# Projections moved into an attention's first steps, parted loads, and norms applied by ScalarE, in a one-core decoder kernel

## The chip, the cores and the metric

One core of a Trainium2 chip runs the whole program in one launch. A time is the device time of that core in microseconds (us); lower is better.

## The reference, cut to what matters

Six stages follow each other, each `x = layernorm(x + stage(x))`, on 32 sequences of 128 tokens of 128 numbers. Those that the change touches:

```
x = LN(x + attn(x @ Wq.T, x @ Wk.T, x @ Wv.T))            # 16 heads of 8; k and v are the same for all heads
x = LN(x + causal_attn(x @ Wq.T, ctx @ Wk.T, ctx @ Wv.T) @ Wo.T)
x = LN(x + ffn(x));  x = LN(x + latent_attn(x))           # not touched but for the first one's closing norm
qh, kh, vh = LN(x@wq)*g+b, LN(ctx@wk)*g+b, LN(ctx@wv)*g+b # "linear" attention: relu, sums over tokens
x = LN(x + LN(linear(qh, kh, vh) @ dense_w + dense_b)*g+b)
x = LN(x + sum_e gate[b, e] * expert_e(x))                # 4 experts: q, k, v = x@W.T + b, attention, MLP
```

## The kernel before

X keeps the stream in SBUF as 128 tokens x 32 sequences x 128. A program works on groups of G=4 sequences (128x512), NG=8 groups. It is a list of blocks, one function each; at a block's end all engines meet, and inside a block each engine runs its own list in written order and waits on semaphores. `pipeline` and `written_out` run a step function over k=0..n-1 with later phases of earlier groups beside it, the first as a hardware loop, the second with every step in the program.

**project** (L836 on) takes a group through: norm of x where it is still owed (DVE statistics `ln_stats` L797 to L809, POOL's power `rstd_on` L827, DVE `ln_apply` L820), POOL copies of x (L856) or of the turned x, PE transposes (L875), ACT's copy out of PSUM, then PE's q (L898), k (L880), v (L883) products, and ACT's (for v with a bias DVE's, L950) evacuations to QT, KT, V. A context group comes by DMA (L842). It is called six times: twice at the start and once for each expert; each time `attention` follows.

**attention** works on 32 items (a sequence with its 16 heads each; 192 in the six attentions) in a pipeline of ten phases: DVE rounds q and k (L541, "hi"), POOL makes the rest (L347), SP loads both into `stack` (L330, L331), PE makes scores (L395, causal masks L390), DVE takes their maximum (L515), PE turns it (L432), POOL casts it into blocks (L366), PE makes logits (L411), ACT takes the exponential (L474), PE mixes (L454). In the steps that fill this pipeline, PE multiplies constants (`keep_up`, L382, 42 and then 6 at a time).

**preset_stacks** writes the zeros and the rows of -1 that `stack` and `blocks` need: memsets by DVE and POOL, one DMA (L293). It runs once at the start and again behind `wide_attention`, which uses the space. The load block ahead of the first has SP's six loads (L2129 to L2134) and 110 semaphore increments by POOL (L2140).

**normalize** ends the second and the last stage; **project_linear** makes q, k, v of the linear attention with two norms: 4 tiles of x, and 12 tiles of products in PSUM (bn statistics L797, apply L820), then gamma by POOL (L1566) and beta by DVE (L1618). **linear_attention** follows, in which ACT evacuates at L1736. **gates** (L1817 on) picks experts from x; it stands between the first expert's project and its attention.

## Time and profile before

| | us |
|---|---|
| median of 3 runs (lowest, highest) | 3239.57 (3238.45, 3252.93) |
| profiled execution, its own time | 3241.18 |
| its span | 3239.3 |
| PE busy | 2602.2 |
| DVE busy | 2213.7 |
| POOL busy | 1828.5 |
| ACT busy | 1563.7 |

Busy times are sums over a span in which stages have different limits, so they are read stage by stage: a row of the windows view gives the busy time of every engine between two times of the span.

### The profile page before, as it was taken

What the parts mean: (1) busy time and instruction counts of PE and PEld (TensorE: products, weight loads), DVE (VectorE), ACT (ScalarE), POOL (GpSimd) and SP (SyncE); (2) the same over time, 40 slices, a digit from 0 to 9 for tenths busy, and PEclk for the clock granted to TensorE, in tenths of its full rate; (3) what the DMA queues carried; (4) which work ended last, traced back from release to release, by engine and by line L of the source; (5) the groups of instructions that cost most, each with busy time, mean ns of one, the idle gap of its engine ahead of it and who ended that gap; (6) DMA issues with size and microseconds to landing.
All of it is one profiled execution on the core that took longest, in us unless ns stands there. A gap on an engine that the chain in (4) does not pass through costs nothing. (4 is left out here: it accounts for less than half of the span.)

```text
span 3239.3 us, 72427 instructions
## 1 busy us (share of the span) xinstructions
PE 2602.2 (80%) x22340; PEld 1773.7 (55%) x22340; DVE 2213.7 (68%) x5592; ACT 1563.7 (48%) x3062; POOL 1828.5 (56%) x2159
## 2 busy tenths in 40 slices
PE   5889968999789998778996354797789779868973
PEld 3555645667556665436774332465456446545652
DVE  1774667777567775566776977587667848685877
ACT  2664546777247774225663001374257327524741
POOL 2764646666146663169884533475466537554754
PEclk9999989999999999899997677899899889989997
DMA  3222200000000000000000000120022012101300
GB/s 127 85 70 68 72 32 1 0 0 0 1 1 0 0 0 1 16 0 1 0 0 18 10 0 16 59 94 12 18 88 74 0 46 96 39 0 63 99 3 26
DMA packets 98573, 100.21 MB, mean 31 GB/s; under 512 B 10144, under 2 KB 94432, under 8 KB 97760
## 3 DMA queue, kind: packets, MB, share of 16 engines
q1 hardware_dynamic: 98400, 98.04, 9.2%
q8 instruction: 92, 1.51, 0.2%
q14 instruction: 81, 0.66, 0.1%
HBM read 17.06 MB, written 2.10 MB: 6 GB/s over the span
## 5 line engine op out<-in xcount | busy, mean ns | idle before, releaser
L515 DVE TENSOR_REDUCE small<-banks 128x8 f32<-128x1024 f32 x384 | 465.6, 1218 | 194.4 <-PE banks L395 192.3
L366 POOL CAST blocks<-stack 32x512 fp32r<-32x512 f32 x768 | 474.7, 618 | 89.1 <-PE banks L411 32.9
L474 ACT ACTIVATE ring<-banks 128x1024 f32<-128x1024 f32 x384 | 393.3, 1024 | 183.1 <-PE banks L411 175.4
L827 POOL TENSOR_TENSOR small<-small,C 128x4 f32<-128x4 f32 (+1 forms) x144 | 175.2, 1218 | 396.8 <-DVE small L809 396.8
L411 PE MATMUL banks<-blocks,stack 128*128 128x512 f32 x768 | 307.5, 478 | 22.7 <-ACT ring L474 11.3
L1142 ACT ACTIVATE arena<-banks,arena 128x128 f32<-128x128 f32 x512 | 191.7, 461 | 129.2 <-DVE arena L1219 129.2
L454 PE MATMUL banks<-ring 128*32 128x128 f32 x6144 | 211.0, 279 | 3.2 <-ACT ring L488 1.4
L347 POOL TENSOR_TENSOR arena<-arena,ring 128x256 f32<-128x256 f32 x192 | 140.1, 737 | 117.1 <-PE banks L411 59.2
L1031 PE MATMUL banks<-W,arena 128*128 128x512 f32 x384 | 203.5, 613 | 2.6 <-ACT arena L1177 2.6
L454 PEld LDWEIGHTS banks<-ring 128*32 128x32 f32 x6144 | 159.1, 111 | 74.4 <-issue 43.0
L1019 POOL TENSOR_TENSOR arena<-arena,C 128x16 f32<-128x16 f32 x64 | 185.9, 2905 | 12.8 <-DVE arena L1245 12.4
L411 PEld LDWEIGHTS banks<-blocks,stack 128*128 128x128 f32 x768 | 126.6, 196 | 75.3 <-ACT ring L474 65.3
L1042 PEld LDWEIGHTS banks<-arena 128*128 128x128 f32 x1024 | 124.7, 192 | 69.6 <-ACT arena L1168 55.6
L395 PE MATMUL banks<-stack 32*128 32x128 f32 x3072 | 131.4, 288 | 39.1 <-DMA stack<-arena 21.3
L1198 DVE TENSOR_TENSOR arena<-banks,arena 128x512 f32<-128x512 f32 x128 | 88.5, 691 | 104.9 <-ACT arena L1135 104.9
L1956 ACT ACTIVATE arena<-banks,W 128x512 f32<-128x512 f32 x128 | 87.9, 687 | 147.3 <-PE banks L1938 146.9
L395 PEld LDWEIGHTS banks<-stack 32*128 32x128 f32 x3072 | 104.5, 190 | 89.1 <-issue 56.7
L1042 PE MATMUL banks<-arena 128*128 128x65 f32 x1024 | 141.9, 282 | 10.8 <-ACT arena L1168 9.4
L483 ACT ACTIVATE small<-banks 32x128 f32<-32x128 f32 x192 | 50.8, 265 | 204.2 <-POOL blocks L366 148.0
L727 DVE TENSOR_REDUCE mx<-banks 128x4 f32<-128x512 f32 x128 | 88.0, 688 | 79.0 <-PE banks L650 79.0
L1929 PE MATMUL banks<-W,arena 128*128 128x128 f32 x1024 | 135.3, 296 | 6.5 <-ACT arena L1956 6.5
L1011 POOL TENSOR_TENSOR arena<-arena 128x512 f32<-128x512 f32 x64 | 83.6, 1307 | 98.4 <-DVE arena L1203 92.8
(263 smaller groups left out, 6758.4 us busy)
## 6 DMA issues: line engine op xcount, KB each, us to landing
stack<-ring SPq DMA_DIRECT2D x384, 128.0 KB, 2.1
stack<-arena SPq DMA_DIRECT2D x192, 128.0 KB, 2.1
W<-experts SPq DMA_DIRECT2D x4, 1220.0 KB, 5.4
W<-weights SPq DMA_DIRECT2D x1, 4422.0 KB, 16.3
ring<-ctx_t SPq DMA_DIRECT2D x16, 256.0 KB, 2.8
blocks<-small SPq DMA_DIRECT2D x192, 16.0 KB
out<-X SPq DMA_DIRECT2D x8, 256.0 KB, 2.3
C<-consts SPq DMA_DIRECT2D x1, 643.0 KB, 4.4
```

Source lines behind the costliest of these rows:

```text
L347: pool.tensor_tensor(part, part, m.SHI[:, t.slot, which], ALU.subtract).then_inc(s.lo_ready.sem, 1)
L366: pool.tensor_copy(m.QB[rows, t.par, :, j, :], m.Qd[rows, t.slot, :, t.half].bitcast(F32)).then_inc(s.blocked.sem, 1)
L395: last = pe.matmul(m.ps[j][:, r * S:(r + 1) * S], m.Qd[rows, t.slot, r, t.half], m.Kd[rows, t.slot, r, t.half], start=not causal, stop=Tru ...
L411: last = pe.matmul(m.ps[4 + a][:, :], m.Kd[:, t.slot, 2 * u + a, t.half], m.QB[:, t.par, 2 * u + a].rearrange("p j s -> p (j s)"), start=n ...
L454: last = pe.matmul(m.ps[6][32 * j:32 * j + 32, r * S:(r + 1) * S], m.VS[:, r * HU + j, :], m.PTS[:, (2 * t.at + r // 2) % 3, r % 2, j * S: ...
L474: act.activation(m.PTS[:, (2 * t.at + u) % 3], m.banks[:, 4:6, :], ACT.Exp, scale=scale).then_inc(s.exped.sem, 1)
L515: dve.tensor_reduce(m.mxs[:, t.par, 2 * u:2 * u + 2, :], m.banks[:, 2 * u:2 * u + 2, :].rearrange("p j (r s) -> p j r s", r=NU), AXX, ALU. ...
L827: pool.tensor_tensor(m.rv[:, p, 0:n], m.ve[:, p, 0:n], m.c("minus_half")[:, 0:n], ALU.pow).then_inc(s.rstd.sem, 1)
L1019: pool.tensor_tensor(fields.RN[:, 1 - p, :], fields.SS.rearrange("p i h -> p (i h)"), m.c("minus_half")[:, 0:2 * LH], ALU.pow).then_inc(s. ...
L1031: pe.matmul(m.ps[bank][:, :], fields.HT[:, q, :], wqkv[:, at * LH * LD:(at + 1) * LH * LD], start=True, stop=True).then_inc(done.sem, 1)
L1042: last = pe.matmul(m.ps[7 if u == 0 else 2][:, c * (LD + 1):(c + 1) * (LD + 1)], fields.PT[:, u, c * S:(c + 1) * S], fields.V[:, q, 2 * c ...
L1142: last = act.activation(fields.PR[:, u, c * S:(c + 1) * S], m.ps[4 + u][:, c * S:(c + 1) * S], ACT.Exp, bias=fields.bias[:, u, c:c + 1], s ...
```

## The change

- `project` is gone. A `Projection` (three instances of its parameters: with norm and context, with norm, without) hands each engine its part inside `attention`: the groups' steps stand in steps 0 to 4 of the attention's pipeline. PE turns x straight from X, one PSUM bank serves each of turn, q, k, v, and DVE normalizes one group ahead in place. Its statistics stand two groups ahead. DVE's "hi" now waits for `q_ready` and `k_ready`, and ACT's copy of v for `v_ready`, in the loop too.
- The memsets of the first `preset_stacks` stand in the load block, X comes in PARTS = 4 loads, the rows of -1 between the first and the others, and W last. PE waits for each part apart.
- The second `preset_stacks` is gone: ACT writes the same values inside `linear_attention`.
- `ln_halves` (DVE), `ln_scales` (POOL: power and a product) and `ln_finish` (ACT: x * scale + bias) do the norms of `normalize` and `project_linear`; the latter has one more phase, and the last norm's residual add goes from POOL to DVE.
- `gates` stands behind the first expert's attention.

The diff, cut:

```diff
+def minus_ones_loaded(sp, m, s, ones):
+    sp.wait_ge(*s.preset(1))
+    sp.dma_start(m.Kd[15:128:16].bitcast(F32), ones).then_inc(s.preset.sem, 16)
+    sp.wait_ge(*s.preset(17))
...
+class Projection:
+    TURNS = {0: (0, 1), 1: (2,), 2: (3,), 3: (4,), 4: (5, 6, 7, 8)}
...
+    def steps_of(self, step, i, q):
+        if isinstance(i, int) and i == 0:
+            for k in self.TURNS.get(q, ()):
+                step(k, k % 2, k < NG, k > 0)
+    def sync(self, sp, k, p, this, before):
++        if self.ctx is not None and this:
+            sp.wait_ge(*s.v_done(k - 1))
+            sp.dma_start(m.CT[:, p, :], self.ctx[:, self.cols(k)]).then_inc(s.ct_loaded[p].sem, 16)
+    def gpsimd(self, pool, k, p, this, before):
++        if self.ln:
+            for g in range(0 if k == 0 else k + 2, min(k + 3, NG)):
+                rstd_on(pool, m.front, s, g, g % 2, G)
+    def tensor(self, pe, k, p, this, before):
++        if self.turn and this:
...
+            for j in range(G):
+                last = pe.transpose(m.ps[4][:, j * S:(j + 1) * S], m.X[:, k * G + j, :], m.c("ident"))
+            last.then_inc(s.x_turned.sem, 1)
+        if before:
+            g, q = k - 1, 1 - p
...
+            x = m.XTA[:, self.cols(g)]
+            pe.wait_ge(*s.q_ready(g))
+            pe.matmul(m.ps[5][:, :], self.wq, x, start=True, stop=True).then_inc(s.q_done.sem, 1)
+            if self.ctx is not None:
+                pe.wait_ge(s.ct_loaded[q].sem, 16 * (g // 2 + 1) + s.ct_loaded[q].base)
+                x = m.CT[:, q, :]
+            pe.wait_ge(*s.k_ready(g))
+            pe.matmul(m.ps[6][:, :], self.wk, x, start=True, stop=True).then_inc(s.k_done.sem, 1)
+            pe.wait_ge(*s.v_ready(g))
+            for j in range(G):
+                last = pe.matmul(m.ps[7][:, j * D:(j + 1) * D], x[:, j * S:(j + 1) * S], self.wv, start=True, stop=True)
+            last.then_inc(s.v_done.sem, 1)
+        if k == NG:
+            pe.wait_ge(*s.q_ready(NG))
+            pe.wait_ge(*s.k_ready(NG))
+            pe.wait_ge(*s.v_ready(NG))
+    def scalar(self, act, k, p, this, before):
++        if self.turn and this:
+            act.wait_ge(*s.x_turned(k + 1))
+            act.activation(m.XTA[:, self.cols(k)], m.ps[4][:, :], ACT.Copy).then_inc(s.xt_ready.sem, 1)
+        if before:
+            g = k - 1
+            act.wait_ge(*s.q_done(g + 1))
...
+            act.wait_ge(*s.k_done(g + 1))
...
+            if self.bv is None:
+                act.wait_ge(*s.v_done(g + 1))
+                act.activation(m.V[:, g * G:(g + 1) * G, :, 0:HD],
+                               m.ps[7][:, :].rearrange("p (b h d) -> p b h d", b=G, h=H),
+                               ACT.Copy).then_inc(s.v_ready.sem, 1)
+    def vector(self, dve, k, p, this, before):
++        if self.ln:
+            x = lambda g: lambda j: m.X[:, g * G + j, :]
+            if k == 0:
+                ln_stats(dve, m.front, s, 0, 0, G, x(0), 1e-5)
+                ln_stats(dve, m.front, s, 1, 1, G, x(1), 1e-5)
+                ln_apply(dve, m.front, s, 0, 0, G, x(0), x(0)).then_inc(s.xn_ready.sem, 1)
+            if k + 2 < NG:
+                ln_stats(dve, m.front, s, k + 2, p, G, x(k + 2), 1e-5)
+            if k + 1 < NG:
+                ln_apply(dve, m.front, s, k + 1, 1 - p, G, x(k + 1), x(k + 1)).then_inc(s.xn_ready.sem, 1)
+        if before and self.bv is not None:
+            g = k - 1
+            dve.wait_ge(*s.v_done(g + 1))
...
-            FIRST, FILLING = 24, 6
+            FILLING = 6
             def keep_up(n):
...
             def step(i, q, on):
-                if on[0] and not on[LAG_T]:
-                    keep_up(FIRST if not on[1] else FILLING)
+                front.steps_of(lambda *at: front.tensor(pe, *at), i, q)
                 if on[LAG_S]:
...
+                    made = min(t.chunk // 2 + 1, NG) if isinstance(t.chunk, int) else NG
+                    dve.wait_ge(*s.q_ready(made))
+                    dve.wait_ge(*s.k_ready(made))
...
+def ln_halves(dve, m, s, g, p, n, src, eps):
+    dve.wait_ge(*s.nmean(g - 1))
+    ln_stats(dve, m, s, g, p, n, src, eps, halves=True)
+def ln_scales(pool, m, s, g, p, n):
+    rstd_on(pool, m, s, g, p, n)
+    pool.wait_ge(*s.rstd(g + 1))
+    pool.tensor_tensor(m.nm[:, p, 0:n], m.sm[:, p, 0:n], m.rv[:, p, 0:n], ALU.mult).then_inc(s.nmean.sem, 1)
+def ln_finish(act, m, s, g, p, n, src, dst):
+    act.wait_ge(*s.nmean(g + 1))
+    for j in range(n):
+        last = act.activation(dst(j), src(j), ACT.Identity, bias=m.nm[:, p, j:j + 1], scale=m.rv[:, p, j:j + 1])
+    return last
...
 def normalize(nc, m, s, *, add=None, keep_to=None, out=None):
+    x = lambda g, j: m.X[:, dyn(g * G + j, 1), :].rearrange("p a d -> p (a d)")
     with nc.Block() as block:
...
+                pool.wait_ge(*s.xn_ready(g - 1))
+                ln_scales(pool, m, s, g, p, G)
...
+            def step(g, p, on):
+                if add is not None:
+                    dve.wait_ge(*s.xn_ready(g - 1))
+                    dve.tensor_tensor(m.XN2[:, p], m.X[:, dyn(g * G, G), :], add[:, dyn(g * G, G), :],
+                                      ALU.add).then_inc(s.summed.sem, 1)
+                    dve.wait_ge(*s.summed(g + 1))
+                ln_halves(dve, m, s, g, p, G, (lambda j: x(g, j)) if add is None else (lambda j: m.XN2[:, p, j, :]), 1e-5)
+            pipeline(dve, NG, 1, step)
+        @block.scalar
+        def _(act):
+            def step(g, p, on):
+                ln_finish(act, m, s, g, p, G, (lambda j: x(g, j)) if add is None else (lambda j: m.XN2[:, p, j, :]),
+                          lambda j: x(g, j)).then_inc(s.xn_ready.sem, 1)
+                if keep_to is not None:
                     act.wait_ge(*s.xn_ready(g + 1))
                     act.activation(keep_to[:, dyn(g * G, G), :], m.X[:, dyn(g * G, G), :], ACT.Copy)
-                pipeline(act, NG, 1, step)
+            written_out(NG, 1, 2, paired(step))
...
+                if on[0]:
+                    pool.wait_ge(*s.xn_ready(k - 1))
+                    ln_scales(pool, m, s, k, p, G)
                 if on[1]:
-                    rstd_on(pool, m.second, s.second, g, q, 3 * G)
...
+                    pool.wait_ge(*s.norm2(k - 2))
+                    ln_scales(pool, m.second, s.second, k - 1, 1 - p, 3 * G)
...
-                act.wait_ge(*s.x_turned(k + 1))
-                act.wait_ge(*s.q_done(k - 1))
-                act.activation(f.XT[:, p, :], m.ps[p][:, :], ACT.Copy).then_inc(s.xt_ready.sem, 1)
-                act.activation(m.X[:, dyn(k * G, G), :], f.XN[:, p], ACT.Copy).then_inc(s.x_kept.sem, 1)
-            pipeline(act, NG, 1, step)
+                if on[0]:
+                    act.wait_ge(*s.x_turned(k - 1))
+                    ln_finish(act, m, s, k, p, G, lambda j: m.X[:, dyn(k * G + j, 1), :].rearrange("p a d -> p (a d)"),
+                              lambda j: f.XN[:, p, j, :]).then_inc(s.xn_ready.sem, 1)
+                    act.wait_ge(*s.xn_ready(k + 1))
+                    act.activation(m.X[:, dyn(k * G, G), :], f.XN[:, p], ACT.Copy)
+                    act.wait_ge(*s.x_turned(k + 1))
+                    act.wait_ge(*s.q_done(k - 1))
+                    act.activation(f.XT[:, p, :], m.ps[p][:, :], ACT.Copy).then_inc(s.xt_ready.sem, 1)
+                if on[1]:
+                    g, q = k - 1, 1 - p
+                    act.wait_ge(*s.based(g - 1))
+                    qkv = lambda j: m.ps[2 + 2 * (j // G) + q][:, (j % G) * D:(j % G + 1) * D]
+                    ln_finish(act, m.second, s.second, g, q, 3 * G, qkv,
+                              lambda j: f.U[:, q, j, :]).then_inc(s.norm2.sem, 1)
+            written_out(NG, 2, 2, paired(step))
...
+                if on[3]:
...
-                if on[0]:
-                    dve.wait_ge(*s.x_turned(k - 1))
-                    dve.wait_ge(*s.x_kept(k - 1))
-                    ln_apply(dve, m, s, k, p, G, x, lambda j: f.XN[:, p, j, :]).then_inc(s.xn_ready.sem, 1)
...
-            pipeline(dve, NG, 3, step)
+            pipeline(dve, NG, 4, step)
...
+                if isinstance(k, int) and k == 0:
+                    act.activation(ones, bcast(m.c("ones")[0:96, 0], 1, PAIR), ACT.Copy, scale=-1.0)
+                    act.activation(m.Kd.rearrange("p c r s -> p (c r s)"), bcast(zero, 1, 3072), ACT.Copy
+                                   ).then_inc(s.preset.sem, 1)
+                if isinstance(k, int) and k == 1:
+                    act.activation(m.Qd.rearrange("p c r s -> p (c r s)"), bcast(zero, 1, 3072), ACT.Copy)
+                if isinstance(k, int) and k == NG:
+                    act.activation(m.QB.rearrange("p a r j s -> p (a r j s)"), bcast(zero, 1, 4096), ACT.Copy)
...
+            def sequences(i):
+                some = slice(i * B // PARTS, (i + 1) * B // PARTS)
+                sp.dma_start(m.X[:, some, :], x[some].rearrange("b s d -> s b d")).then_inc(x_loaded[i], 16)
             sp.dma_start(m.ring[:, 0:CCOLS - CKEPT], consts[:, CKEPT:CCOLS]).then_inc(w_loaded, 16)
             sp.dma_start(m.C[:, :], consts[:, 0:CKEPT]).then_inc(w_loaded, 16)
-            sp.dma_start(m.X[:, :, :], x.rearrange("b s d -> s b d")).then_inc(x_loaded, 16)
-
-            sp.dma_start(m.early, weights[:, 0:WEARLY]).then_inc(x_loaded, 16)
+            sp.dma_start(m.early, weights[:, 0:WEARLY]).then_inc(early_loaded, 16)
+            sequences(0)
+            minus_ones_loaded(sp, m, s, ones)
+            for i in range(1, PARTS):
+                sequences(i)
             sp.dma_start(m.W[:, :], weights[:, WEARLY:WCOLS]).then_inc(rest_loaded, 16)
-            sp.wait_ge(x_loaded, 32)
+            sp.wait_ge(early_loaded, 16)
 
...
+            pool.memset(m.Qd.bitcast(F32), 0.0)
+            pool.memset(m.QB[:, 1].bitcast(F32), 0.0)
 
         @block.vector
         def _(dve):
             dve.memset(m.small[:, :], 0.0)
+            dve.memset(ones, -1.0)
+            dve.memset(m.Kd.bitcast(F32), 0.0).then_inc(s.preset.sem, 1)
+            dve.memset(m.QB[:, 0].bitcast(F32), 0.0)
             dve.wait_ge(w_loaded, 32)
...
-        project(nc, m, s, ln=e == 0, source="x" if e == 0 else "xt", ctx=None, wq=we("wq"), wk=we("wk"), wv=we("wv"),
-                bq=we("bq"), bk=we("bk"), bv=we("bv"), keep=e == 0)
+        front = Projection(m, s, ln=e == 0, turn=e == 0, ctx=None, wq=we("wq"), wk=we("wk"), wv=we("wv"),
+                           bq=we("bq"), bk=we("bk"), bv=we("bv"))
+        attention(nc, m, s, front, causal=False, scale=r8, w_out=we("ow"), target="y")
         if e == 0:
             gates(nc, m, s)
-        attention(nc, m, s, causal=False, scale=r8, w_out=we("ow"), target="y")
         expert_mlp(nc, m, s, we, e)
```

PE at the end of the second expert's projections and the start of its attention, before (`stack` holds the rounded q and k; L382 are the constant products):

```order
L898 MATMUL banks<-ring,W 128x512
L880 MATMUL banks<-ring,W 128x512
L883 MATMUL banks<-W,ring 128x128 x4
L836 UNCONDITIONAL_BRANCH
L375 UNCONDITIONAL_BRANCH
L382 MATMUL banks<-ident_bf,causal_bf 128x512 x42
L395 MATMUL banks<-stack 128x128 x16
L382 MATMUL banks<-ident_bf,causal_bf 128x512 x6
L395 MATMUL banks<-stack 128x128 x16
L432 MATMUL banks<-C,small 128x128
```

The same place now; L343, L348 and L351 are the q, k and v products, L511 the scores:

```order
L351 MATMUL banks<-W,arena 128x128 x4
L511 MATMUL banks<-stack 128x128 x16
L343 MATMUL banks<-arena,W 128x512
L348 MATMUL banks<-arena,W 128x512
L351 MATMUL banks<-W,arena 128x128 x4
...
L351 MATMUL banks<-W,arena 128x128 x4
L511 MATMUL banks<-stack 128x128 x16
L547 MATMUL banks<-C,small 128x128
```

The block's end and the 48 constant products are gone, and the first item's scores stand between the fourth and the fifth group's products.

ACT in the loop of project_linear, before (`ring` is its scratch space):

```order
L1600 ACTIVATE ring<-banks 128x512
L1601 ISA
L1601 ACTIVATE X<-ring 128x512
L1598 REGISTER_ALU
L1599 REGISTER_ALU
```

And now:

```order
L963 ACTIVATE ring<-X,small 128x128 x4
L1602 ACTIVATE X<-ring 128x512
L1605 ACTIVATE ring<-banks 128x512
L963 ACTIVATE ring<-banks,small 128x128 x12
```

Sixteen activations of one tile each have joined the two of a group.

SP at the start of the program, before:

```order
L2129 DMA ring<-consts 128x256
L2130 DMA C<-consts 128x1286
L2131 DMA X<-x 128x32x128
L2133 DMA arena<-weights 128x896
L2134 DMA W<-weights 128x8844
L2126 UNCONDITIONAL_BRANCH
L290 UNCONDITIONAL_BRANCH
L293 DMA stack<-ring 8x12x256
```

And now (L444 is the attention's first load of a stack):

```order
L2153 DMA ring<-consts 128x256
L2154 DMA C<-consts 128x1286
L2155 DMA arena<-weights 128x896
L2151 DMA X<-x 128x8x128
L283 DMA stack<-ring 8x12x256
L2151 DMA X<-x 128x8x128 x3
L2160 DMA W<-weights 128x8844
L2146 UNCONDITIONAL_BRANCH
L437 UNCONDITIONAL_BRANCH
L444 DMA stack<-ring 32x4x256
```

The rows of -1 stand ahead of three parts of X and of W, and W is the last load ahead of the attention's.

## Rows read from the trace of the kernel before

**Rows 1.** Windows: us, busy (instructions) of PE, PEld, DVE, ACT, POOL, PEclk, DMA, GB/s

```profile
0.00:29.00 29.00, 0.00 (x0) 0.00 (x0) 5.73 (x7) 0.10 (x1) 4.76 (x7) 1.00 0.77 275
29.00:57.00 28.00, 26.77 (x128) 17.99 (x128) 0.00 (x0) 19.72 (x33) 4.68 (x8) 1.00 0.00 0
...
219.00:255.00 36.00, 28.01 (x129) 18.41 (x130) 21.57 (x112) 16.73 (x32) 13.26 (x16) 0.86 0.18 59
...
462.00:486.00 24.00, 0.00 (x0) 0.00 (x0) 20.93 (x113) 5.03 (x8) 8.38 (x10) 0.50 0.00 0
1736.00:1743.00 7.00, 0.00 (x0) 0.00 (x0) 4.90 (x5) 0.00 (x0) 4.40 (x2) 0.57 0.05 14
1743.00:1865.00 122.00, 48.18 (x224) 41.84 (x224) 103.78 (x377) 8.92 (x16) 59.68 (x40) 0.61 0.05 18
...
1998.00:2039.00 41.00, 27.84 (x128) 18.02 (x128) 30.63 (x145) 15.77 (x24) 17.83 (x25) 0.85 0.09 31
2039.00:2047.00 8.00, 1.06 (x4) 0.68 (x4) 6.47 (x15) 0.21 (x1) 3.48 (x1) 0.61 0.00 0
...
2318.00:2344.00 26.00, 23.58 (x97) 14.66 (x98) 7.06 (x32) 10.99 (x16) 4.84 (x8) 0.88 0.13 48
2344.00:2513.00 169.00, 149.54 (x1992) 103.72 (x1992) 114.19 (x210) 104.77 (x192) 109.70 (x192) 0.96 0.24 79
...
3202.00:3239.30 37.30, 0.00 (x0) 0.00 (x0) 21.69 (x112) 0.00 (x0) 17.96 (x16) 0.50 0.20 56
```

**Rows 2.** Timeline: the second item's scores in four attentions

```profile
69.59 0.67 PE L395 MATMUL banks<-stack 32*128 32x128 f32 x16 [1.16 <-DVE small L515]
...
268.21 1.02 PE L390 MATMUL banks<-causal_bf,ident_bf 128*128 128x512 bf16 x4 [1.16 <-DVE small L515]
...
2061.46 0.67 PE L395 MATMUL banks<-stack 32*128 32x128 f32 x16 [1.15 <-DVE small L515]
...
2356.35 0.67 PE L395 MATMUL banks<-stack 32*128 32x128 f32 x16 [1.16 <-DVE small L515]
```

**Rows 3.** Timeline of the start: time, length, engine, line, operation, [idle before, releaser]

```profile
2.81 8.78 SPq L2133 DMA_DIRECT2D arena<-weights  x1
...
21.01 0.81 SPq L293 DMA_DIRECT2D stack<-ring  x1
...
28.84 1.16 POOL L856 COPY ring<-X 128x512 f32<-128x512 f32 x2 [7.06 <-DVEq L836]
```

**Rows 4.** DMA issues on the page: KB, us to landing

```profile
W<-weights SPq DMA_DIRECT2D x1, 4422.0 KB, 16.3
...
stack<-ring SPq DMA_DIRECT2D x384, 128.0 KB, 2.1
```

**Rows 5.** Waits of POOL's queue in the load block

```profile
L2140 POOLq EVENT_SEMAPHORE  x110: 17/17/17, 0.7 to 9.6; - x110
```

**Rows 6.** Groups of the page: busy, mean ns, idle before, releaser

```profile
L515 DVE TENSOR_REDUCE small<-banks 128x8 f32<-128x1024 f32 x384 | 465.6, 1218 | 194.4 <-PE banks L395 192.3
...
L1142 ACT ACTIVATE arena<-banks,arena 128x128 f32<-128x128 f32 x512 | 191.7, 461 | 129.2 <-DVE arena L1219 129.2
```

**Rows 7.** Windows, one group each: project (first expert, second expert), project_linear

```profile
2016.60:2020.90 4.30, 3.28 (x19) 2.14 (x18) 4.07 (x20) 1.97 (x3) 2.48 (x4) 1.00 0.01 2
...
2326.90:2329.50 2.60, 2.60 (x14) 1.64 (x13) 0.88 (x4) 1.36 (x3) 0.61 (x1) 1.00 0.00 0
...
1768.50:1782.20 13.70, 6.36 (x29) 5.45 (x28) 12.77 (x47) 1.11 (x2) 7.56 (x6) 0.63 0.06 19
```

**Rows 8.** Timeline of ACT in linear_attention

```profile
1970.62 0.60 ACT L1736 ACTIVATE ring<-banks 128x512 f32<-128x512 f32 x1 [13.46 <-PE banks L1713]
```

**Rows 9.** Timeline of project_linear

```profile
1761.38 3.91 DVE L820 TENSOR_SCALAR ring<-banks,small 128x128 f32<-128x128 f32 x12
...
1765.32 2.47 DVE L797 BATCH_NORM_STATS2 small<-banks 128x6 f32<-128x128 f32 x12
...
1765.44 3.13 PE L1573 MATMUL banks<-W,ring 128*128 128x128 f32 x16 [0.16 <-DVE ring L820]
```

More of the change, by code:

```diff
@@ L311, in attention @@
+def attention(nc, m, s, front, *, causal, scale, w_out, target):
     LAG_S, LAG_M, LAG_T, LAG_MIX, LAG_O, LAG_W, LAG_X = 3, 4, 5, 6, 7, 8, 9
@@ L1661, in _ @@
             dve.memset(f.V1[:, :, D:N], 1.0)
+    ones, zero = m.ring[0:96, 6144:6144 + PAIR], m.c("lower")[:, 0]
     with nc.Block() as block:
+        @block.sync
+        def _(sp):
+            minus_ones_loaded(sp, m, s, ones)
         @block.gpsimd
@@ L2148, in _ @@
             dve.tensor_copy(m.band_bf[:, :], m.ring[:, S:2 * S]).then_inc(built, 1)
+    s.close(preset=17)
     r8 = float(HD) ** -0.5
[L2151 to L2155 removed]
+    front = Projection(m, s, ln=False, turn=True, ctx=None, wq=w("a_wq"), wk=w("a_wk"), wv=w("a_wv"),
+                       loaded=x_loaded)
+    attention(nc, m, s, front, causal=False, scale=r8, w_out=None, target="x")
+    front = Projection(m, s, ln=True, turn=True, ctx=ctx_t, wq=w("x_wq"), wk=w("x_wk"), wv=w("x_wv"))
+    attention(nc, m, s, front, causal=True, scale=r8, w_out=w("x_wo"), target="x")
     normalize(nc, m, s, keep_to=m.XR)
```

282 lines of the change are left out of this document (82 added, 200 removed).

## The prediction

> **What bounds the kernel now.** I read the windows by stage first, because every stage has its own limit. Where a `project` runs (29 to 57, 219 to 255, 1998 to 2039, 2318 to 2344 [rows 1]), PE is busy 26.8 of 28 us, 28.0 of 36, 27.8 of 41, 23.6 of 26, so in two of the four PE's products are the limit. In the attention behind it (2344 to 2513) PE is busy 149.5 of 169. Project and attention never overlap, since a block ends between them. So the timeline comes next: in each attention it shows when the second item's scores stand on PE, because from there on both kernels run the same steps [rows 2]. Before the second scores PE has one set of scores (0.67) and constants to multiply; the fill of the attention (round, load a stack, score) costs 12 to 14 us after each project: 69.6 − 57.2, 268.2 − 254.7, 2356.35 − 2343.7. (Each project's start and end are within 0.7 us of the windows of rows 1.) In the start (0 to 29 [rows 1]) no engine is busy over 6 of 29 us and DMA has 0.77 of its time: loads bound it. In project_linear and both norms DVE is busy 103.8 of 122, 20.9 of 24, 21.7 of 37.3; PE idles or is half used.
>
> **Start and first attention.** Before, the issue of the early weights is held 8.8 us behind X, the rows of -1 are issued at 21.0, behind W, which takes 16.3 us to land, and the project opens at 28.84 [rows 3, 4]. Now they are issued as soon as POOL's semaphore increments (to 9.6) [rows 5] have reached `preset` and DVE's memset is done, and land by about 13. Then three parts of X (1.5 MB of 2.1) follow, and W's issue, held as X's successor was, lets SP go when they are nearly through: 1.5 MB at the 241 to 275 GB/s of the start is 6 us, so the block ends near 19.4. Bounds: 15 (if W's issue is not held; POOL's two memsets, 4.4 us, end at 14.0) and 21. Behind it PE has the old 28.0 us of products and one set of scores with a wait, 1.2. Second scores: 19.4 + 28.0 + 1.2 = 48.6 instead of 69.6: **−21.0** (−17 to −25). W lands some 16.3 us after its issue, near 35; the attention's first stack loads queue behind it on SP, and the first scores, which PE meets behind four groups' products, at 19.4 + 15, are due then. So I cost that wait at nothing; it is what is late next.
>
> **Cross attention.** The fill costs 13.5 − 1.2 = 12.3 less. Against it: the third context group's load stands behind six stack loads in SP's list and their wait for POOL (an estimate: 3 us, an issue and a landing of 2.1 [rows 4]); DVE's first two maxima, 1.2 each [rows 6], stand ahead of the last groups' statistics (1.9; the rest is covered, since DVE has 21.6 us of work beside PE's 28.0 [rows 1]); 0.4 for causal products. **−6.9** (−3 to −11).
>
> **First expert.** Gates moves 8.3 us (2039 to 2047 [rows 1], and its block's end) behind the attention, which saves nothing by itself. Without it the second scores stood at 2053.2. A group is DVE's here (4.07 of 4.30 busy [rows 7]), and stays so: 2038.7 + 1.2 + 0.5 = 2040.4. **−12.8** (−9 to −14).
>
> **The other three.** PE is busy all of a group's 2.60 us [rows 7]. The fill's 12.65 less 1.2 is 11.45; against it the first stack's landing (2.1 [rows 4], all on PE's path since four groups last only 10 us) and DVE's v addition behind its "hi" work (0.9 a group [rows 7]), for it the POOL copy and part of the block's end (2.0 together): −10.45 each, **−31.4** (−25 to −36).
>
> **Second preset block.** Its window is 7.0 us, 0.4 of which is its neighbours': **−6.6**. ACT's memsets of 3072 to 4096 elements are about 3 us each (an estimate from 0.60 for 512 with a start of about 0.2: 0.8 ns an element [rows 8]) and stand where it waits up to 13.5 us for PE [rows 8]; without that cover they would cost 9.
>
> **project_linear.** A period is 13.7 us, DVE busy 12.8 [rows 7]. DVE gives away apply on 12 tiles, 3.91 [rows 9], and on 4, 1.2 by the same rate, and keeps statistics (2.47 on 12 [rows 9]) and the small steps and sums: some 9.0. ACT's price is not in this stage. The nearest row is L1142, 512 activations of the same 128x128 from PSUM with bias and scale pointers: 191.7 us in all, 0.374 each [rows 6]. So 12 tiles are 4.3, and the loop of one group's bank is finish 4.3, PE's products 3.1 [rows 9] (2.1 at the higher clock, 4.1 if all is at the lower), turning 1.1, its copy 0.6: 9.1 to 9.4. With hand-overs the period is 9.8 (8.5 to 11). Eight periods save 8 × 3.9 = 31; the added phase costs one gamma (3.8) and beta (1.9) with waits, 7. **−24** (−17 to −29). The Trainium skill, "ScalarE: Activation LUTs", section "What ACT_TABLE_LOAD costs", gives 186 ns and 0.833 ns an element, 93 ns more for each pointer and 93 ns back where activations follow each other: 386 ns. By it twelve tiles would be 4.6, and the term 1 or 2 us smaller. Its "Rules for kernel authors" send additions and products to VectorE, which speaks against the change; here the row decides: DVE has 3.91 for 12 tiles, 0.326 each, so the work does get dearer, but it goes to an engine that is busy 8.9 of 122 us [rows 1].
>
> **Norms.** The first: 23.7 us, DVE-bound at 20.9/8 = 2.6 a group; now ACT has 4 × 0.374 and a copy of 0.6 (5.03/8 [rows 1]), 2.15 a group, **−3.3** (0 to −5). The last: 34.4 us before its stores' landing; a group there goes DVE, POOL's power, DVE in turn. Now two groups are on their way at once and each takes about 2.4 DVE (21.69/8 = 2.7 [rows 1], less 1.2 for the apply, and the add for it at 0.7 to 0.9), 1.5 POOL (its instructions are 17.96/16 = 1.1, one becomes a power and a small product), 1.6 ACT, so 5.5 for two: **−9.7** (−6 to −12).
>
> **Waits.** "hi" and ACT's copy of v wait in the loop for values long there; some 0.01 us for each of the 192 items (32 sequences in six attentions): **+2**.
>
> **Sum.** 21.0 + 6.9 + 12.8 + 31.4 + 6.6 + 24 + 3.3 + 9.7 − 2 = 113.7. The profiled execution's own time is 3241.2 (1.9 above its span); it gives 3127.5, and as it lies 1.6 above the median, the forecast is 3126.
>
> **Rivals.** Measurement tells about 0.5%, 16 us, from no change.
> - *Forecast as told*, 0.70. Range of its own 3106 to 3146: the terms' bounds hardly fall on one side together.
> - *project_linear's loop closes slowly*, 0.10. PE's granted clock is 0.61 there [rows 1]; with products at 4.1, and ACT's in-order list that puts the next group's four tiles ahead of the bank's twelve, the period is 12 and the term 6: 3144. For it: ACT, now the centre of the loop, waits for DVE, POOL and PE. Against: two banks alternate.
> - *The waits cost 0.1 us an item*, 0.08: 192 × 0.1 = 19, 3144. For it: attention has DVE at 114 of 169 us busy and a chain through it; against: a wait that is fulfilled shows no gap in the rows.
> - *W is in the way*, 0.07. If the block opens at 15, W lands behind the first scores; if at 19.4 and W takes longer with X's tail ahead, the stacks land at 45: +10, 3136. The Trainium skill, "DMA: Bandwidth & Descriptors", section "Queues, rings and completion order", says that each DMA engine takes the descriptors of one issuing engine in ring order, which would make the stacks wait for all of W. The trace agrees: the rows of -1, issued at 21.0, held the block until 28.8, just behind W's landing at 11.6 + 16.3.
> - *The other side: PE loses its clock*, 0.05. The constant products keep PE fed through the fill; now it waits there, and if the granted clock then stays at 1.2 GHz in the first items of six attentions, or comes and goes, products get longer. The six attentions have 192 items, so 113.7 are gone at 0.59 us an item, of which each has 149.5/32 = 4.7 us of PE (2344 to 2513 [rows 1]): a clock lower by an eighth throughout decides. For it: 0.50 where PE has nothing to do, 0.61 where half [rows 1]. Against: 0.96 in an attention, whose own work keeps PE at 149.5 of 169. Lower by a sixth all through would cost 4.7/6 × 192 = 150: 3276. The Trainium skill, "TensorE: Matmul & The Clock Gate", section "What's actually happening", has the low clock as the default and activity as what lifts it; by it the fill's loss ends as soon as items flow, a few us.
>
> **How the numbers follow.** The forecast is the first case. The range 3098 to 3152 takes in its terms' bounds downward and the three middle cases upward. Faster by over 0.5% are the first four cases, 0.95; the last is split: 0.02 where it about eats the gain, 0.03 where more.
>
> **What would show it.** Second scores near 48.6, and in the cross attention 42 us after the block's opening, in the later experts 27.4 us after. X's parts landed before PE wants them. PE's first item of scores without a long wait for the stack at the start, with 2 us in experts 2 to 4. A project_linear period near 9.8 with ACT's twelve tiles at 4.3. Granted clock in attention still 0.96. Wrong would be: scores later than 52 at the start, a period over 11, or an attention longer than before between its second scores and its end.

## The result, and the profile after

| | before | changed |
|---|---|---|
| median, us (lowest, highest) | 3241.22 (3238.45, 3252.93), 4 runs | 3119.6 (3116.69, 3121.69), 4 runs |
| span of the profiled execution | 3239.3 | 3114.9 |

The ratio is 0.9618 (0.9596 to 0.9639). The forecast was 3126, from 3098 to 3152, against 3239.6; the gain was to be 113.7 and the two spans differ by 124.4. A trace shows one execution: it was the fastest of its kernel for the changed kernel, for Groups placed otherwise and for Constants back, and the slowest, 4 to 8 us above the median, for W ahead, The changed kernel again, The waits out of the loop, Gamma left out and Both.

The timeline of the changed kernel's start, where [rows 2] and [rows 3] answer (L335 turns x, L511 are the scores, L283 the rows of -1, L2151 the parts of X, L2160 W):

```profile
9.57 0.81 SPq L283 DMA_DIRECT2D stack<-ring  x1
12.38 2.65 SPq L2151 DMA_DIRECT2D X<-x  x3
15.07 1.60 SPq L2160 DMA_DIRECT2D W<-weights  x1
...
17.32 1.09 PE L335 MATMUL banks<-C,X 128*128 128x128 f32 x4 [17.32 <-PEq L2146]
...
33.38 0.67 PE L511 MATMUL banks<-stack 32*128 32x128 f32 x16
...
46.79 0.67 PE L511 MATMUL banks<-stack 32*128 32x128 f32 x16 [0.84 <-issue]
```

PE starts at 17.3 instead of 28.8, and the second scores stand at 46.79, not 69.59. The first scores, at 33.4, wait for nothing: W, 15.9 us from issue to landing here, was in by 31, and the stacks behind it.

The same view in the cross attention (L348 is the k product, L351 the v product, L944 finishes the norm of x, L506 is the causal mask of the second scores):

```profile
205.58 1.12 PE L335 MATMUL banks<-C,X 128*128 128x128 f32 x4 [6.16 <-DVE X L944]
...
224.69 2.07 PE L348 MATMUL banks<-ring,arena 128*128 128x512 f32 x2 [2.86 <-DMA ring<-ctx_t]
226.56 1.67 PE L351 MATMUL banks<-arena,ring 128*128 128x128 f32 x8
...
234.89 0.66 PE L335 MATMUL banks<-C,X 128*128 128x128 f32 x4 [2.01 <-DVE X L944]
...
244.66 1.02 PE L506 MATMUL banks<-causal_bf,ident_bf 128*128 128x512 bf16 x4 [0.84 <-issue]
```

And in the second expert (L343 is the q product, L547 turns the maxima):

```profile
2241.77 2.05 PE L343 MATMUL banks<-arena,W 128*128 128x512 f32 x2 [12.05 <-PEq L2206]
...
2255.65 0.67 PE L511 MATMUL banks<-stack 32*128 32x128 f32 x16 [1.55 <-DMA stack<-arena]
...
2268.09 0.67 PE L511 MATMUL banks<-stack 32*128 32x128 f32 x16 [1.14 <-issue]
2268.69 0.33 PE L547 MATMUL banks<-C,small 128*128 128x128 f32 x1
```

The three waits that were forecast are there, at 2.86 for the context (3), 2.01 for DVE (1.9) and 1.55 for the stack (2.1). Behind the first of them the same k product takes 2.07 instead of the 1.02 of its neighbours; from 224.5 to 228.5 the granted clock is 0.58. The signs that were named for the place of the second scores came near: 46.8 (forecast 48.6), 26.3 us behind the opening in the second expert (27.4), and 44.3 behind the first statistics in the cross attention (42).

The windows of the changed kernel, columns as in [rows 1]: the first attention behind its second scores, the cross attention's first 44 us, project_linear, the first and the second expert's first steps, the second expert's attention behind them, the last normalize:

```profile
46.80:184.40 137.60, 118.17 (x1658) 77.89 (x1658) 101.60 (x183) 87.00 (x144) 97.58 (x171) 0.93 0.26 85
201.00:245.00 44.00, 32.07 (x150) 20.77 (x151) 24.63 (x120) 18.67 (x32) 15.10 (x19) 0.81 0.27 84
...
1711.70:1803.00 91.30, 42.95 (x224) 38.97 (x224) 69.14 (x248) 56.34 (x144) 61.06 (x56) 0.67 0.08 24
1937.70:1977.20 39.50, 28.19 (x144) 18.56 (x145) 31.05 (x152) 15.77 (x24) 10.97 (x12) 0.87 0.21 72
2241.70:2268.10 26.40, 23.64 (x114) 14.60 (x115) 10.71 (x40) 11.00 (x16) 2.82 (x4) 0.94 0.32 108
2268.10:2404.00 135.90, 121.02 (x1732) 86.39 (x1732) 105.33 (x183) 92.95 (x170) 101.76 (x178) 0.97 0.27 86
...
3085.50:3114.90 29.40, 0.00 (x0) 0.00 (x0) 18.31 (x88) 13.17 (x32) 9.69 (x16) 0.50 0.25 72
```

Project_linear is 91 us long instead of 122; DVE's 103.8 have become 69.1, ScalarE's 8.9 are 56.3, and none of them fills the stage. One period of it in the timeline, where [rows 9] answers (L1605 copies the turned x, L963 finishes a norm, L1572 multiplies):

```profile
1755.95 0.60 ACT L1605 ACTIVATE ring<-banks 128x512 f32<-128x512 f32 x1 [2.62 <-PE banks L1590]
1756.45 4.30 ACT L963 ACTIVATE ring<-banks,small 128x128 f32<-128x128 f32 x12
...
1758.87 2.47 DVE L919 BATCH_NORM_STATS2 small<-banks 128x6 f32<-128x128 f32 x12 [0.61 <-PE banks L1572]
...
1760.56 1.70 ACT L963 ACTIVATE ring<-X,small 128x128 f32<-128x128 f32 x4
1760.88 3.44 PE L1572 MATMUL banks<-W,ring 128*128 128x128 f32 x16 [2.14 <-ACT ring L963]
...
1764.16 0.60 PE L1590 MATMUL banks<-C,ring 128*128 128x128 f32 x4
...
1764.80 0.60 ACT L1605 ACTIVATE ring<-banks 128x512 f32<-128x512 f32 x1 [1.87 <-PE banks L1590]
1765.29 4.30 ACT L963 ACTIVATE ring<-banks,small 128x128 f32<-128x128 f32 x12
...
1768.85 2.47 DVE L919 BATCH_NORM_STATS2 small<-banks 128x6 f32<-128x128 f32 x12
```

Statistics of 12 tiles stand at 1758.87 and 1768.85, 9.98 apart. From finish to finish (4.30) runs the loop that was forecast: PE's products, turning, the copy, the next finish. The distances are not equal over the stage, though, so here are the first and the last of the eight statistics in DVE's timeline, before:

```profile
1753.23 2.47 DVE L797 BATCH_NORM_STATS2 small<-banks 128x6 f32<-128x128 f32 x12 [6.30 <-PE banks L1573]
...
1847.58 2.47 DVE L797 BATCH_NORM_STATS2 small<-banks 128x6 f32<-128x128 f32 x12
```

And now:

```profile
1721.58 2.47 DVE L919 BATCH_NORM_STATS2 small<-banks 128x6 f32<-128x128 f32 x12 [6.92 <-PE banks L1572]
...
1785.95 2.47 DVE L919 BATCH_NORM_STATS2 small<-banks 128x6 f32<-128x128 f32 x12 [1.74 <-PE banks L1572]
```

Seven distances took 94.4 us and take 64.4, on average 13.5 and 9.2. That is 30.0 of the stage's 30.3; behind the last statistics it has 16.6 us before and 16.7 now.

By stages, from the two timelines (before less after): the start to its second scores 22.8; fill of the cross attention 5.5, of the first expert 14.5, of the others 11.5, 12.8 and 12.7; second preset block 6.7; project_linear 30.3; first and last normalize 1.9 and 8.5 (the last up to its last computation, ahead of the stores' landing). All else together is 2.8 longer. Behind its second scores the first attention is 4.8 longer (from 149.7 to 154.5) and two others are 1.2 and 1.1 longer, while three are shorter by 2.7, 2.6 and 2.7; the experts' MLPs, whose program is the same, are 3.7 longer in sum.

### The profile page after: what moved, and what is told of

The parts are those of the page before. It is cut to its first block and busy times, and to the rows that moved or that the text cites. A ratio compares the mean times of both kernels' runs of the same rounds, so it can differ in the third digit from the quotient of the medians.

```text
span 3114.9 us, 71203 instructions
## 1 busy us (share of the span) xinstructions
PE 2533.4 (81%) x22052; PEld 1743.0 (56%) x22052; DVE 2163.5 (69%) x5405; ACT 1649.3 (53%) x3258; POOL 1784.8 (57%) x2125
## 5 line engine op out<-in xcount | busy, mean ns | idle before, releaser
L970 POOL TENSOR_TENSOR small<-small,C 128x4 f32<-128x4 f32 (+1 forms) x128 | 155.7, 1216 | 413.0 <-DVE small L933 410.4
L1023 POOL TENSOR_TENSOR arena<-arena,C 128x16 f32<-128x16 f32 x64 | 186.0, 2907 | 12.8 <-DVE arena L1249 12.4
L511 PE MATMUL banks<-stack 32*128 32x128 f32 x3072 | 130.7, 287 | 44.5 <-DMA stack<-arena 24.9
L511 PEld LDWEIGHTS banks<-stack 32*128 32x128 f32 x3072 | 103.8, 189 | 92.5 <-issue 49.2
L476 POOL TENSOR_TENSOR small<-small 128x16 f32<-128x16 f32 x192 | 46.0, 240 | 176.1 <-DVE small L642 175.8
L1945 PE MATMUL banks<-W,arena 128*128 128x128 f32 x1024 | 137.8, 300 | 6.5 <-ACT arena L1972 6.5
L1945 PEld LDWEIGHTS banks<-W,arena 128*128 128x128 f32 x1024 | 133.9, 215 | 12.6 <-ACT arena L1972 6.4
## 6 DMA issues: line engine op xcount, KB each, us to landing
W<-weights SPq DMA_DIRECT2D x1, 4422.0 KB, 15.9
```

The costliest lines, as they stand in the source:

```text
L511: last = pe.matmul(m.ps[j][:, r * S:(r + 1) * S], m.Qd[rows, t.slot, r, t.half], m.Kd[rows, t.slot, r, t.half], start=not causal, stop=Tru ...
L970: pool.tensor_tensor(m.rv[:, p, 0:n], m.ve[:, p, 0:n], m.c("minus_half")[:, 0:n], ALU.pow).then_inc(s.rstd.sem, 1)
L1023: pool.tensor_tensor(fields.RN[:, 1 - p, :], fields.SS.rearrange("p i h -> p (i h)"), m.c("minus_half")[:, 0:2 * LH], ALU.pow).then_inc(s. ...
L1945: last = pe.matmul(m.ps[5 + p][:, j * D:(j + 1) * D], HH[:, p, c, j * S:(j + 1) * S], w("l2")[:, c * D:(c + 1) * D], start=c == 0, stop=c ...
```

## The experiments

Each kernel was timed beside the kernel before on its own chip, 3235 to 3244 there. Times are medians. "Stretch" is the time from the second to the last scores of an attention.

**Norms alone.** The kernel before with `ln_halves`, `ln_scales`, `ln_finish`, `normalize` and `project_linear` of the changed one.

```diff
-                    ln_apply(dve, m.second, s.second, g, q, 3 * G, qkv, ...
+                    ln_finish(act, m.second, s.second, g, q, 3 * G, qkv, ...
```

> The kernel before, with the norms of project_linear and of both normalize stages applied by ScalarE (the last one's residual add on DVE) and nothing else. If the terms add and none leans on another, the three stages come out as in the changed kernel: project_linear 91 us long instead of 121, the first normalize 22 instead of 24, the last 8 to 9 shorter; in all 40 us less, 3200, ratio 0.987. My terms as predicted (24, 3.3, 9.7) would give 37 less, 3204. Rival: the norms gained in the changed kernel only since something ahead of them had changed; then the gain is well under 37.

Measured: 3199.4, ratio 0.988 (0.9863 to 0.9896), 40 us less. Project_linear lasts from 1740.0 to 1830.5. The norms lean on nothing else, and my 37 was near.

**Loads and presets alone.**

```diff
             sp.dma_start(m.W[:, :], weights[:, WEARLY:WCOLS]).then_inc(rest_loaded, 16)
-            sp.wait_ge(x_loaded, 32)
+            sp.wait_ge(early_loaded, 16)
+            for i in range(PARTS):
+                sp.wait_ge(x_loaded[i], 16)
...
-    preset_stacks(nc, m, s)
```

> The kernel before, with the loads in parts, the presets inside the load block and inside linear_attention, but with projections in blocks of their own, which open when all of X has landed. Theory: the first project opens near 19 instead of 28.8 and the second preset block (6.7) is gone: about 16 us less, 3225, ratio 0.995, and linear_attention keeps its 133 us, since ACT's memsets stand where it waits. Rival 1: the early opening is given back, as W lands later and the first stack load waits for it: only 7 to 10 less. Rival 2: ACT's memsets are not covered: linear_attention is up to 9 us longer.

Measured: 3228.7, ratio 0.9968 (0.9956 to 0.9981): 10.8 less by the medians, 15 by the profiled spans (3224.2). The timeline of its first transpose and first two scores:

```profile
21.66 1.97 PE L858 MATMUL banks<-C,ring 128*128 128x128 f32 x8 [21.66 <-POOL ring L839]
...
58.36 0.67 PE L378 MATMUL banks<-stack 32*128 32x128 f32 x16
61.59 0.67 PE L378 MATMUL banks<-stack 32*128 32x128 f32 x16 [1.15 <-DVE small L498]
```

Second scores come 8.0 earlier, not 10; the rest is the second block, 6.7. The first scores show no wait for the stack, so W's later landing gives nothing back here. Linear_attention is no longer than before (131.4 against 133.2), so ACT's writes are covered. What is left of 121.6 when both parts' gains are taken off, some 66 to 71, is the projections': by my terms 63 (21.0 less the 9.4 of the opening, 6.9, 12.8 and 31.4). That is a remainder: no run has the projections alone, nor the move of `gates`.

**X in one load.**

```diff
-    PARTS = 4
+    PARTS = 1
```

> The changed kernel with X in one load instead of four; the rows of -1 still stand between X and W. Theory: what opened the program early is that the rows of -1 no longer stand behind W; parts give little, since the block waits for the rows of -1, which now queue behind all of X: opening 17 to 20 instead of 17.1, the second scores 0 to 3 us later than 46.8, the time 3120 to 3123. Rival: the parts are what gives the start its gain, then the second scores come 5 us later or more.

The timeline of its start:

```profile
9.57 0.85 SPq L283 DMA_DIRECT2D stack<-ring  x1
14.99 0.34 SPq L2160 DMA_DIRECT2D W<-weights  x1
...
15.98 1.08 PE L335 MATMUL banks<-C,X 128*128 128x128 f32 x4 [15.98 <-PEq L2146]
...
45.04 0.67 PE L511 MATMUL banks<-stack 32*128 32x128 f32 x16 [0.84 <-issue]
```

Measured: 3117.8, ratio 0.9631 (0.9608 to 0.9654), as the changed kernel. It opens at 16.0, 1.3 earlier. The issue of W starts at the same time (14.99; 15.07 in the changed kernel), since SP now waits 4.6 us for the rows of -1, which queue behind all of X, instead of issuing three parts (2.65) behind a wait of 2.0; but that issue takes 0.34 instead of 1.60. The parts give nothing here.

**W ahead of the rows of -1**, and all of X too, as before the change.

```diff
-            sequences(0)
-            minus_ones_loaded(sp, m, s, ones)
-            for i in range(1, PARTS):
+            for i in range(PARTS):
                 sequences(i)
             sp.dma_start(m.W[:, :], weights[:, WEARLY:WCOLS]).then_inc(rest_loaded, 16)
+            minus_ones_loaded(sp, m, s, ones)
```

> The changed kernel with W issued ahead of the rows of -1, the order of before. Theory: the block's end waits for the rows of -1 behind W, so it opens near 28 instead of 17.1, and the first stack load no longer has W ahead: second scores near 58, all else as in the changed kernel: 11 us more, 3130. Rival: the rows of -1 do not queue behind W's data; the opening moves by less than 3 us.

The timeline of its start (W is L2158 here):

```profile
8.43 1.60 SPq L2158 DMA_DIRECT2D W<-weights  x1
10.07 0.80 SPq L283 DMA_DIRECT2D stack<-ring  x1
...
26.21 1.08 PE L335 MATMUL banks<-C,X 128*128 128x128 f32 x4 [26.21 <-PEq L2146]
```

Measured: 3132.5, ratio 0.9665 (0.9649 to 0.9681), 13 to 14 more than the changed kernel. The rows of -1 are issued within 0.5 us of where they were, and the block opens 9 us later: they wait for W's data. It is not X's, since with X in one load the rows of -1 stood behind all of X too, and the block opened at 16.0. It is this order, with the early presets, that opened the program early. Second scores come 9.1 later (55.9); the 4 to 5 us that the time is longer beyond that are not of the start, and no run shows their cause.

**The changed kernel again.**

> The changed kernel again, beside the next ones: 3116 to 3122. Its first attention took 4.8 us longer from its second scores to its end than that of before (154.5 against 149.7), with a granted clock of 0.89 in 90 to 120 us. If that is chance of the clock, it is another number this time (between 148 and 156); if the change costs it there, 154 to 155 again.

Measured: 3118.7, ratio 0.9628 (0.9615 to 0.9641). Its first attention's stretch is 140.8 at a granted clock of 0.90, against 137.6 in the first trace and 133.0 before; to its end it is 3.3 us longer than in the first trace, so over the 154 to 155 that were to show a cost of the change and over the 148 to 156 of chance. In all ten other traces with the projections inside the attention it is 132.9 to 137.9, in the three with projections in blocks of their own 133.0 to 134.8. So it is mostly longer, by an amount that varies.

**The waits out of the loop.**

```diff
-                    dve.wait_ge(*s.q_ready(made))
+                    if isinstance(t.chunk, int) and t.chunk // 2 < NG:
+                        dve.wait_ge(*s.q_ready(t.chunk // 2 + 1))
```

(k_ready and v_ready likewise.)

> The changed kernel with the waits for q_ready, k_ready and v_ready only in the written-out first steps, not in the loop. My term: 2 us of gain at most, not to be told from zero (0.999 to 1.001 of the changed kernel). The rival of the prediction: 0.1 us for each item, so 10 to 19 us less (loop items only), 3101 to 3110.

Measured: 3126.7, ratio 0.9655 (0.9642 to 0.9669). Nothing is gained, so the rival with 0.1 us an item is out; that it came 8 us higher neither theory had. The traced execution took 3135.1, 8 us above the median, so it does not show the usual one. It is 18.3 us longer than the changed kernel's traced one, and the four experts' attentions are 16.7 of that; the stretches of the last three are 136.8, 139.5 and 138.3, at 0.95, 0.95 and 0.94 of the clock. Why they are longer stays open.

**Groups placed otherwise.**

```diff
+            if who == "sync":
+                turns = {0: (0, 1), 1: (2, 3), 3: (4,), 4: (5, 6, 7, 8)}
+            elif not self.turn or self.ctx is not None and who != "tensor":
+                turns = {0: (0, 1), 1: (2,), 2: (3,), 3: (4, 5), 4: (6, 7, 8)}
```

> The changed kernel with its groups placed otherwise. In the cross attention SP loads the fourth context group ahead of the first stack, and DVE, ACT and POOL take group 5 ahead of the first maximum; in experts 2 to 4 a fifth group's products stand ahead of the first scores. Theory: the waits seen there were of order alone: PE's 2.9 us for the context and 2.0 for DVE go in the cross attention, and the 1.7 that products lose at half clock behind the first; in the experts the 1.5 us wait for the stack. So second scores 4 to 6 us earlier in the cross attention and 1 to 1.5 in each of three experts: 8 to 10 us less, 3110. Rival: the stack then lands later and DVE's first maximum comes later by as much, and nothing is won.

From PE's timeline in its cross attention, the sixth group's k product:

```profile
231.57 1.63 PE L353 MATMUL banks<-ring,arena 128*128 128x512 f32 x2 [4.47 <-DMA ring<-ctx_t]
```

Measured: 3121.6, ratio 0.9637 (0.9624 to 0.965), no gain. The fourth group's wait and DVE's are gone, but the sixth group's context is now late: its load stands behind the second pair's six stack loads. The second scores stand 43.8 us behind the first statistics, against 44.3. In experts 2 to 4, where 1 to 1.5 us each was expected, they come 0.8, 0.5 and 0.3 us earlier. I had taken a wait away without asking what is late next.

**Context first.** The same with one number moved on SP.

```diff
-                turns = {0: (0, 1), 1: (2, 3), 3: (4,), 4: (5, 6, 7, 8)}
+                turns = {0: (0, 1), 1: (2, 3), 3: (4, 5), 4: (6, 7, 8)}
```

> The kernel of the run on the groups' places once more, with SP now loading both the fifth and the sixth context group ahead of the second pair's stack, where that run had shown a wait of 4.5 us for the sixth. Theory: no context wait over 1 us is left, and the cross attention's second scores stand 38 to 40 us behind its opening instead of 43.4; 4 to 5 us less than the changed kernel's in that place, 3114. Rival: the wait goes to the next load in the list again (the seventh group or the second stack), 43 as before.

The same product in PE's timeline, and the second item's masks, with the scores right behind:

```profile
231.09 1.13 PE L353 MATMUL banks<-ring,arena 128*128 128x512 f32 x2 [0.58 <-DMA ring<-ctx_t]
236.56 1.02 PE L511 MATMUL banks<-causal_bf,ident_bf 128*128 128x512 bf16 x4 [0.84 <-issue]
237.52 0.67 PE L516 MATMUL banks<-stack 32*128 32x128 f32 x16
```

Measured: 3114.2, ratio 0.9612 (0.9599 to 0.9625). The largest context wait left is 0.58, and the second scores stand 38.0 us behind the first statistics (199.5), at 237.5. The place of one load in SP's list is the only difference from the run above, so it was worth 5.8 us of the cross attention there.

**Constants back.**

```diff
+                if not front.turn and on[0] and on[1] and not on[LAG_T]:
+                    keep_up(FILLING)
```

> The changed kernel with six constant products (1.3 us) put back into each of the pipeline steps 1 to 4 of experts 2 to 4, the attentions that leave the bank free. Theory: granted clock does not hang on them once items flow; second scores come 2 to 4 us later in each (5.2 of products, less waits that they fill), and the rest of the attention is as long: 6 to 12 us more in all, 3126 to 3132. Rival: without them PE runs its first items at the lower clock, and with them the stretch behind the second scores is shorter by 3 us or more in each; then the time is no longer than the changed kernel's.

Measured: 3126.0, ratio 0.9657 (0.9642 to 0.9672), 6 to 7 more, as the theory had it; but its two parts came otherwise. The window of the second expert's stretch:

```profile
2272.90:2403.20 130.30, 118.09 (x1737) 85.57 (x1736) 104.89 (x182) 92.94 (x170) 100.32 (x177) 1.00 0.28 90
```

130.3 at 1.00 of the clock instead of 135.9 at 0.97; the next two are 134.1 and 132.6. The three stretches are 397.0 in sum, against 405.3 and 407.6 in the two traces of the changed kernel: 8 to 11 shorter, which is the rival's mechanism. But the second scores come 4.5, 4.7 and 6.0 us later, not 2 to 4: 15 us, more than the stretches give back.

**Constants in the gap.**

```diff
+                    if on[LAG_T] and not on[LAG_MIX] and not causal:
+                        keep_up(8)
                     scores(Item(i, q, LAG_S))
```

> The changed kernel with eight constant products (1.7 us) ahead of the third item's scores in the five attentions without a causal mask, where PE waits 2.3 us for DVE's maximum. The traces so far show that the stretch from the second to the last scores is 130.3 us at a granted clock of 1.00 and 135 to 141 at 0.97 to 0.90, and that the clock falls just behind the second scores, where PE is busy half the time. Theory: with the gap filled the clock holds there, each of the five stretches is 130 to 134 us, and the time 10 to 20 us less than the changed kernel's: 3099 to 3109. Rival: the clock falls anyway some microseconds later, since PE still waits for ScalarE and POOL behind the third scores; then the stretches stay at 134 to 138 and the time at 3117 to 3121.

The first 18 us behind the second scores of the first attention, first in the window of the changed kernel:

```profile
46.80:64.80 18.00, 13.69 (x127) 7.72 (x128) 9.73 (x12) 6.04 (x11) 7.94 (x15) 0.81 0.15 47
```

With the constants in the gap:

```profile
47.20:65.20 18.00, 15.34 (x174) 9.04 (x174) 11.62 (x16) 7.63 (x13) 9.70 (x18) 1.00 0.20 63
```

And before the change:

```profile
69.60:87.60 18.00, 13.30 (x119) 7.28 (x119) 8.88 (x13) 5.39 (x9) 11.04 (x20) 0.72 0.15 47
```

Measured: 3116.9, ratio 0.9621 (0.9608 to 0.9634). Here the clock held and the stretch is 133.6 at 0.98; in the others it is 136.1, 132.9, 134.7 and 137.8, at 0.96, 0.99, 0.99 and 0.96. In sum 675.1 against 677.3 and 683.7 in the two traces of the changed kernel. Whole times differ by 2 to 3 us, within what separates two runs of one kernel. So the first attention went by the theory, and the time by the rival.

**Gamma left out.** The kernel leaves out POOL's product by gamma: it is cut to 16 numbers.

```diff
-                        pool.tensor_tensor(u, u, bcast(m.w("y_gamma"), 1, G), ALU.mult)
+                        pool.tensor_tensor(u[:, 0:1, 0:16], u[:, 0:1, 0:16], ...
```

> The changed kernel, but in project_linear POOL multiplies only 16 numbers of one tile by gamma instead of four tiles, three times a group: the product by gamma is left out. In the changed kernel's trace DVE's small operations of 0.15 to 0.18 us take 1.03 to 1.24 while POOL's gamma products (1.24 each) run. Theory: they are held by them; without the products the small ones are at 0.18 again, and the period falls from 9.9 to between 8 (ScalarE's 7.2 with hand-overs) and 9: project_linear 76 to 84 us instead of 91. Rival: the long ones are DVE's own pipeline, waiting for a result just written; then they stay, and the period falls by less than 0.5.

DVE's small operations of the same kind in the timeline of the changed kernel:

```profile
1764.81 3.72 POOL L1565 TENSOR_TENSOR ring<-ring,W 128x512 f32<-128x512 f32 x3
1765.08 1.03 DVE L923 TENSOR_TENSOR small<-small 128x4 f32<-128x4 f32 x1
...
1766.10 1.24 DVE L925 SCALAR_TENSOR_TENSOR small<-small 128x4 f32<-128x4 f32 x1
1767.37 1.18 DVE L929 TENSOR_TENSOR small<-small,C 128x4 f32<-128x4 f32 x1
```

And without the product by gamma:

```profile
1758.60 0.17 DVE L923 TENSOR_TENSOR small<-small 128x4 f32<-128x4 f32 x1
...
1758.76 0.19 DVE L925 SCALAR_TENSOR_TENSOR small<-small 128x4 f32<-128x4 f32 x1
```

Measured: 3117.7, ratio 0.9618 (0.9603 to 0.9632). The first half of the theory holds: POOL's products held DVE's small operations, three times 1 us a period. The second fails: project_linear is 86.9 long (90.9 between the same two points in the changed kernel), not under 84, with DVE busy 53 of 87. From the first to the eighth statistics of 12 tiles it takes 64.4 us with the products and without them, so the period has not fallen at all; the 4 us are nearly all behind the last statistics (13.0 instead of 16.7), where beta waits for gamma. DVE does not set the period; what does is the loop through ScalarE and PE, as far as its rows show, for no run shortens that loop.

**Both.** The context placing with the constants in the gap.

```diff
+                turns = {0: (0, 1), 1: (2, 3), 3: (4, 5), 4: (6, 7, 8)}
...
+                        keep_up(8)
```

> The changed kernel with both the eight constant products of the first of these and the placing of the second. If both theories hold, 15 to 25 us less than the changed kernel's: 3094 to 3104. If only the placing works, 3113 to 3116.

Measured: 3102.6, ratio 0.9575 (0.9562 to 0.9588), 16 to 17 less than the changed kernel and the fastest of all. About 5 of it is the placing, by the medians. The five stretches are 672.0 in sum in the traced execution (3107.9), 5.7 less than with the placing alone (677.7). That by the medians the constants give 12 here and 2 to 3 alone stays open.

## Why the prediction was right

The mechanisms forecast were the ones at work. Of the eight gains five came out larger than forecast, by 0.1 to 6.3 us, and three smaller, by 1.2 to 1.4, which is 11.5 more in sum; 2.8 were lost elsewhere. That a loss of 2 stood in the sum, for another reason, is luck.

- *Start*: 21.0 forecast, 22.8 measured. The step "W's issue, held as X's successor was" failed: it took 1.60 at 15.07 and the block opened at 17.1, not 19.4. The mechanism, rows of -1 behind W or not, is shown by W ahead; the parts that I reckoned with give nothing.
- *W late next*: it was not; 31 against a need at 33.
- *Cross attention*: 6.9, measured 5.5. All waits were there; the term lacked what products lose at the lower clock level behind the context wait, 1.7 in two rows.
- *Experts*: 12.8 and 31.4, measured 14.5 and 37.0. In the first expert the second scores stand 40.9 us behind the end of linear_attention, no later than its `project` had ended before (1997.8 to 2038.7): the 1.7 that I had added to that end did not show. In the others the stack's wait was 1.55 and DVE's v addition showed no wait on PE.
- *Second preset block*: 6.6 against 6.7, covered, ScalarE's writes 2.75 for 3072 elements and 3.61 for 4096.
- *project_linear*: 24, measured 30.3. ScalarE's price (4.30 for 12 tiles, 0.358 each, against 0.374) and the loop were right. The period was forecast to fall from 13.7 to 9.8; the seven distances average 13.5 and 9.2, which is 30.0 us. So the mis-sized term is the 7 for the added phase, which cost nothing that shows: behind the last statistics of 12 tiles stand 16.6 us before and 16.7 now.
- *Norms*: 3.3 and 9.7, measured 1.9 and 8.5. In the first, a group comes every 2.20 us, near the forecast (2.15), instead of every 2.60: 2.8 us over seven distances. Of that 0.7 goes back since the first statistics stand 1.0 us behind the attention's end instead of 0.3, and 0.2 at the stage's own end. In the last, two groups take 5.8 instead of 5.5, four times.
- *Waits*: +2 was forecast and all else did get 2.8 longer, but not by waits: without them nothing is faster.
- *The clock rival* (0.05) did not decide, but its mechanism is real. It is not tied to the removed constants alone: behind the second scores the clock falls in the kernel before as well (0.72 above), and with constants put back the stretches of three experts were 8 to 11 us shorter.
- *A sign of being wrong* did come: the first attention is longer than before behind its second scores, by 4.8. The forecast had no term for that. It goes with a lower clock (0.93 and 0.90 for its stretch, 0.95 before); what makes it fall more there stays open.

## To carry to other kernels

Where a pipeline's fill only waits, put the work of the stage ahead of it into the fill, and place each engine's share in its list by itself: a load's place behind another tile's loads was worth 6 us here, and taking one such wait away only moved it until the next load was moved too. What a block waits for at its end mattered more here than how its loads are cut. Periods forecast from rows held within some 7% (9.8 against 9.2, 2.15 against 2.20, 5.5 against 5.8); what was added to them for one more phase did not (7 against nothing).

## What the runs showed of the hardware

The attentions of experts 2 to 4 run the same steps, and their stretches in the changed kernel and its variants are 130.3 to 139.5 us. They go with the granted clock without being fixed by it: 130.3 at 1.00, 132.4 to 135.9 at 0.97, 135.1 to 139.5 at 0.95, but 136.2 at 0.99 in one case (with the placing and the constants). The first attention, whose steps are a little fewer, has 133.6 at 0.98 and 140.8 at 0.90.

The clock falls to its 1.2 GHz level for part of the first 12 to 18 us behind the second scores, where PE is busy 13.7 of 18 us (0.81 on average). In the first attention it also falls later: in the second trace of the changed kernel it is 0.57 from 100.9 to 106.9, where PE had been busy 4.5 of the 6 us before, and 0.65 from 124.9 to 130.9, where it had been busy 3.9 of 6. With constants in the gap it was 1.00 over the 18 us of the first attention, but the later stretches of that kernel still have 0.96 to 0.99. The time moves by some us between kernels whose other steps are the same, so a change of under 5 us can't be judged by the whole time alone. What tips it stays open.

Three of the six small operations that DVE does for a group of 4 tiles, each on two tiles in SBUF, are held while POOL multiplies large ones: 1.03, 1.24 and 1.18 us in place of 0.16 to 0.19, about one POOL product (1.24) each.
